# Rows of the stacked queries and keys seven partitions apart, and two loads issued later

## The chip, the cores and the metric

The program runs on the 8 cores of one Trainium2 chip. Each core works on one of the 8 sequences of the batch and the cores exchange nothing. The metric is device time in microseconds of the slowest core; before the change the median of 3 runs was 479.65 us.

## What is computed

Three attention layers and two mixtures of experts over a residual stream x (512 tokens of 256 features per core). All three attention layers have 16 heads of 16 features. Layers 0 and 2 attend to a context, layer 1 to its own tokens.

```python
x = x + tanh(g_xattn[0]) * L0_xattn(layernorm(x), ctx, ctx, mask)   # attention layer 0, with a key mask
x = x + tanh(g_ffn[0])   * L0_ffn(layernorm(x))                     # rmsnorm, attention layer 1, rmsnorm, 8 experts, top 2
x = x + tanh(g_xattn[1]) * L1_xattn(layernorm(x), ctx, ctx)         # attention layer 2
x = x + tanh(g_ffn[1])   * L1_ffn(layernorm(x))                     # 8 low-rank experts, top 2
...
scores = einsum('bnlh,bnph->bnlp', q, k) / sqrt(HEAD_DIM); attn = softmax(scores); out = einsum('bnlp,bnph->bnlh', attn, v)
```

## The kernel before

Each engine's instruction stream is written out by hand, one function an engine, with semaphores between them. TensorE (`block.tensor`) runs layer 0, layer 1, the experts, layer 2, the low-rank experts.

**Stacks.** To keep float32 accuracy, a query or key is split into a high and a low part. They are stacked along the partitions, so that one matmul sums high times high, high times low and low times high: `q_stack` and `k_stack` hold for each of 16 heads 128 partitions by 512 tokens. Partitions 0 to 47 are three blocks of 16 features (`Q_ORDER`, `K_ORDER` at line 44 say which part stands in which block); 48 and 49 (`FILL_ROW`, line 43) carry the mask; 126 and 127 (`MAX_ROW`) the negative row maxima; the partitions between are zeros in `q_stack`, so they add nothing. The projected parts lie in `qk_part`, with 64 partitions for the 16 features of the 4 heads of a group. A stack is filled by DMA from there: `load_stack` (line 367) issues, for one group of 4 heads and for Q or K, three transfers of 128 KB on SyncE's queue (SP). For group 0 of layers 0 and 1, two of the six go through GpSimd's queue instead (`stack_again`, line 495). A layer has 24 such transfers for its 4 groups.

**Steps.** `attention` of TensorE goes through steps of 64 units (16 heads by 4 tiles of 128 tokens). In step i it issues the *maximum matmul* of unit i (line 726, all rows up to 125), whose result VectorE reduces to a negative maximum per query (line 1190). 24 steps behind (`LAG`) comes the *second matmul* of unit i - 24 (line 742, all 128 rows, with the maxima in the last two), whose result ScalarE exponentiates (line 992); 8 steps later again the values are weighed (line 796). Three PSUM banks hold maximum results, so in the first 24 steps VectorE's reductions set the pace. From step 13 to 23 a step has an extra small matmul (line 758, `keep_clock`).

**Maximum rows.** When the 16 units of a group are reduced, VectorE splits their maxima into two parts, TensorE transposes them (task "N", line 653: step 18 for group 0, 34 for group 1), ScalarE (VectorE for group 3) copies them to `max_rows`, and SP sends these 16 KB into partitions 126 and 127 of the group's heads (`load_max`, line 396). The second matmul of the group's first unit (steps 24, 40, 56, 72) waits for it. So group 0 of a layer waits twice: for its six stack transfers at step 0, and for its maximum rows at step 24.

**SP's queue** is in order. In a layer it issues the stacks of groups 0 to 3, then the maximum rows of group 0, then the next layer's K, Q and V weights (256 KB each, line 365; GpSimd splits them into two parts, lines 543 and 545), in layer 0 expert 0 (1.5 MB, line 411), and then the maximum rows of groups 1 to 3; in layer 1 the other experts follow. The lines that matter stand here:

```python
            load_max(layer, 0)
            if layer + 1 < LAYERS:
                for kind in KINDS_W:
                    load_w(layer + 1, kind)
            if layer == 0:
                load_expert(0)
            for g in range(1, NG):
                load_max(layer, g)
```

Of the kernel before, what the change touches and what calls it, by code (L numbers as in the profile page):

```python
# [11 lines left out]
F32 = mybir.dt.float32  # L12
# [8 lines left out]
P = 128  # L21
CORES, S, D = 8, 512, 256
H, HD = 16, 16
NT, NC = S // P, D // P
GH = 4
NG = H // GH
# [13 lines left out]
DATA_HIGH_FIRST = ((0, 0), (1, 0), (0, 1))  # L40

FILL_ROW, MAX_ROW = 3 * HD, P - 2
Q_ORDER, K_ORDER = (0, 0, 1), (0, 1, 0)
FILL_AT = 64

# [43 lines left out]
def after(eng, sem, count):  # L90

    if count > 0:
        eng.wait_ge(sem, count)
# [81 lines left out]
def build(nc, ins, out_d):  # L175
# [10 lines left out]
    def x_act_of(task):  # L186
        return act_reads[x_index[task] + 1]

    def x_dve_of(task):
        return dve_reads[x_index[task] + 1]  # L190
# [128 lines left out]
    def tiles_of(dram):  # L319
        return dram.rearrange("(t p) d -> p t d", p=P)  # L320
# [22 lines left out]
    def e_pool_count(e, i):  # L343

        return sum(low_by_pool(*which) for which in SPLITS[:SPLIT_AT[e, i] + 1])

    def e_dve_count(e, i):
        return SPLIT_AT[e, i] + 1 - e_pool_count(e, i)
# [11 lines left out]
    @block.sync  # L360
    def _(sp):
        def load_w(layer, kind):
            m = KINDS_W.index(kind)
            after(sp, w_low, 3 * layer)
            sp.dma_start(w_raw[:, m], ins["att_w"][layer, m]).then_inc(w_loaded[kind], 16)

        def load_stack(layer, op, g):

            dst, order = ((q_stack, Q_ORDER), (k_stack, K_ORDER))[op]
            c, rows = g // (CH // GH), slice(GROUP * (g % (CH // GH)), GROUP * (g % (CH // GH)) + GROUP)  # L370
            task = (layer, "QK"[op], c)
            masked = op == 1 and layer == 0
            for part in range(2):
                if part == 0:
                    sp.wait_ge(*((k0_high, c + 1) if masked else (x_act, x_act_of(task))))
                else:
                    sp.wait_ge(*((k0_low, c + 1) if masked else (x_dve, x_dve_of(task))))
                for r in range(len(order)):
                    if order[r] == part and (layer, op, g, r) not in STACKED_BY_POOL:
                        sp.dma_start(dst[HD * r:HD * r + HD, GH * g:GH * g + GH, :].bitcast(F32),  # L380
                                     qk_part[rows, op, part, c, :].bitcast(F32)).then_inc(stack_loaded[g], 16)

        def load_fill(c, which):
            after(sp, exped, which * UNITS)
            rows = slice(FILL_ROW, FILL_ROW + 2)
            sp.dma_start(k_stack[rows, CH * c:CH * c + CH, :].bitcast(F32),
                         fill_rows[FILL_AT:FILL_AT + 2, which:which + 1, :].bitcast(F32).broadcast_to([2, CH, S])
                         ).then_inc(fill_loaded[c], 16)

        def set_ones(stack, row, heads, signal):  # L390

            count = heads.stop - heads.start
            sp.dma_start(stack[row:row + 2, heads, :].bitcast(F32),
                         fill_rows[FILL_AT:FILL_AT + 2, 2:3, :].bitcast(F32).broadcast_to([2, count, S])).then_inc(signal, 16)

        def load_max(layer, g):

            if g < NG - 1:
                sp.wait_ge(x_act, x_act_of((layer, "N", g)))
            else:  # L400
                sp.wait_ge(x_dve, x_dve_of((layer, "N", g)))
            sp.dma_start(q_stack[MAX_ROW:MAX_ROW + 2, GH * g:GH * g + GH, :].bitcast(F32),
                         max_rows.bitcast(F32)).then_inc(max_loaded[g], 16)

        def load_expert(e):
            if e >= 3:
                sp.wait_ge(e_low_pool, e_pool_count(e - 3, BLOCKS - 1))
                sp.wait_ge(e_low_dve, e_dve_count(e - 3, BLOCKS - 1))
            elif e >= 1:
                sp.wait_ge(pv_done, 2 * NG * NT)  # L410
            sp.dma_start(raw[e % 3], ins["exp_w"][e]).then_inc(raw_loaded[e % 3], 16)

        sp.dma_start(mask_b[:, :], ins["mask"]).then_inc(mask_loaded, 16)
        sp.dma_start(consts[:, 0:CONST_FIRST], ins["consts"][:, 0:CONST_FIRST]).then_inc(const_loaded, 16)
        sp.dma_start(x_res[:, :, :], tiles_of(ins["x"])).then_inc(x_loaded, 16)
        sp.dma_start(c_in[:, :, :], tiles_of(ins["ctx"])).then_inc(ctx_loaded, 16)
        for kind in KINDS_W:
            load_w(0, kind)
        sp.dma_start(consts[:, CONST_FIRST:], ins["consts"][:, CONST_FIRST:]).then_inc(rest_loaded, 16)
        for n in range(LAYERS):  # L420
            sp.dma_start(wo[:, n], ins["att_w"][n, 3]).then_inc(wo_loaded, 16)

        for layer in range(LAYERS):
            if layer == 0:

                sp.wait_ge(fill_made, 5)
                sp.wait_ge(k_set, 1)
                load_fill(0, 0)
                sp.wait_ge(q_set, 1)
                set_ones(q_stack, FILL_ROW, slice(0, CH), ones_set[0])  # L430
                for g in range(2):
                    load_stack(0, 1, g)
                    load_stack(0, 0, g)
                sp.wait_ge(k_set, 2)
                load_fill(1, 0)
                sp.wait_ge(q_set, 2)
                set_ones(q_stack, FILL_ROW, slice(CH, H), ones_set[1])
                for g in range(2, NG):
                    load_stack(0, 1, g)
                    load_stack(0, 0, g)  # L440
            elif layer == 1:
                for c in range(NC):
                    load_fill(c, 1)
                for g in range(NG):
                    load_stack(1, 0, g)
                    load_stack(1, 1, g)
            else:
                sp.wait_ge(y_made, E0 * NT)
                set_ones(k_stack, MAX_ROW, slice(0, H), k_ones_set)
                for g in range(2):  # L450
                    load_stack(2, 1, g)
                sp.wait_ge(q_set, 3)
                for g in range(NG):
                    if g >= 2:
                        load_stack(2, 1, g)
                    load_stack(2, 0, g)
            load_max(layer, 0)
            if layer + 1 < LAYERS:
                for kind in KINDS_W:
                    load_w(layer + 1, kind)  # L460
            if layer == 0:
                load_expert(0)
            for g in range(1, NG):
                load_max(layer, g)
            if layer == 1:
                for e in range(1, E0):
                    load_expert(e)
                sp.wait_ge(e_low_pool, e_pool_count(6, BLOCKS - 1))
                sp.wait_ge(e_low_dve, e_dve_count(6, BLOCKS - 1))
                sp.dma_start(raw0[:, 0:NC * FF], ins["lora_w"][0]).then_inc(lora_loaded, 16)  # L470
                sp.dma_start(raw0[:, NC * FF:2 * NC * FF], ins["lora_w"][1]).then_inc(lora_loaded, 16)
        stores = ((0, 2), (2, 3), (3, 4))
        for start, stop in stores:
            sp.wait_ge(out_made, stop)
            sp.dma_start(tiles_of(out_d)[:, start:stop, :], y_out[:, start:stop, :]).then_inc(out_stored, 16)
        sp.wait_ge(out_stored, 16 * len(stores))
# [3 lines left out]
    def _(pool):  # L480
# [14 lines left out]
        def stack_again(layer, op):  # L495

            dst, at = ((q_stack, 1), (k_stack, 2))[op]
            if (layer, op) == (0, 1):
                pool.wait_ge(k0_high, 1)
            else:  # L500
                pool.wait_ge(x_act, x_act_of((layer, "QK"[op], 0)))
            pool.dma_start(dst[HD * at:HD * at + HD, 0:GH, :].bitcast(F32),
                           qk_part[0:GROUP, op, 0, 0, :].bitcast(F32)).then_inc(again_loaded[layer][op], 16)

        pool.wait_ge(w_low, 3)
        for op in (1, 0):
            stack_again(0, op)
# [43 lines left out]
        for t in range(NT):  # L551
            pool.tensor_scalar(h_res[:, t, :], x_res[:, t, :], mean_var[:, t, 0:1], small[:, 2, t:t + 1],  # L552
                               ALU.subtract, ALU.mult).then_inc(kept, 1)
            if t == 1:
                for op in range(2):
                    stack_again(1, op)
# [834 lines left out]
```

## Time and profile before

| | before |
|---|---|
| median of 3 runs | 479.65 us (479.58 to 479.91) |
| profiled execution, span of the slowest core | 466.6 us (the page gives no other time of it) |
| spans of the 8 cores | 463.9 to 466.6 us |
| TensorE matmul busy | 421.8 us, 90% |
| VectorE, ScalarE, GpSimd busy | 301.6, 195.4 and 136.9 us |
| DMA | 29.34 MB, mean 63 GB/s |

The span runs from the first to the last instruction of the core. PE stands for TensorE's matmuls, PEld for its weight loads, DVE for VectorE, ACT for ScalarE, POOL for GpSimd, SPq for SyncE's queue. "ps L726" is a group of instructions by what it writes and its line in the kernel; a DMA is named by destination<-source. All times are us from the start of the span, unless marked ns. The share of the DMA engines can pass 1, where packets of one engine overlap.

### The profile page before, as it was taken

Reading aid. Unit: us, or ns where it says so; the run is one execution under the profiler, and the core shown is the slowest. Engines: PE = TensorE matmul, PEld = TensorE weight load, DVE = VectorE, ACT = ScalarE, POOL = GpSimd, SP = SyncE. Lnnn points to the kernel's source line nnn. Section 1 sums busy time; section 2 is a strip of 40 time slices with the busy share of each in tenths; the row PEclk is TensorE's granted clock in tenths of the full one; section 3 lists DMA queues with packets and bytes.
Section 4 is the critical chain, followed back from the end, with each engine's and each line's share of the span. In section 5 each row is a group of like instructions: output and inputs, shape, how many; then the busy total and the mean of one; then the engine's idle time right before and its main releaser. Section 6 shows DMA issues by size and latency. Waiting matters only on the chain.

```text
span 466.6 us, 6155 instructions; the slowest of 8 cores (463.9 to 466.6 us)
## 1 busy us (share of the span) xinstructions
PE 421.8 (90%) x2274; PEld 305.2 (65%) x2274; DVE 301.6 (65%) x577; ACT 195.4 (42%) x358; POOL 136.9 (29%) x103
## 2 busy tenths in 40 slices
PE   5488599999866999999899999999989699999996
PEld 5375465546655645477688888888879375553766
DVE  6936778723557787145867777777767499871445
ACT  1330067774300776845533234223212117678242
POOL 6653540000500400043445456455246500000002
PEclk9687979999979899999899999999999769999998
DMA  7249920000399100061023123210201990000001
GB/s 192 98 71 121 175 117 0 2 3 7 53 121 132 38 1 2 3 194 78 17 119 135 42 94 136 94 44 1 90 1 49 121 109 1 3 0 4 0 2 45
DMA packets 11140, 29.34 MB, mean 63 GB/s; under 512 B 1670, under 2 KB 3462, under 8 KB 10086
## 3 DMA queue, kind: packets, MB, share of 16 engines
q1 hardware_dynamic: 10918, 28.42, 29.0%
q0 software_dynamic: 192, 0.52, 0.8%
q8 instruction: 18, 0.29, 0.3%
q14 instruction: 12, 0.10, 0.1%
HBM read 18.52 MB, written 0.52 MB: 41 GB/s over the span
## 4 chain that ended last, share of the span: by engine, by line
PE 77%; DVE 9%; DMA 8%; issue 2%; ACT 2%; SPq 0%; POOL 0%; DVEq 0%
PE ps L815 17%; PE ps L726 12%; PE ps L742 11%; PE ps L832 10%; PE ps L796 10%; PE ps L758 4%; DMA q_stack<-gates_t 4%; DMA q_stack<-qk_part 3%; DVE neg_max L1190 2%; PE ps L631 2%; DMA k_stack<-qk_part 1%; PE ps L618 1%; PE ps L660 1%; PE ps L780 1%; PE ps L868 1%
## 5 line engine op out<-in xcount | busy, mean ns | idle before, releaser
L1190 DVE TENSOR_REDUCE neg_max<-ps 128x1 f32<-128x512 f32 x192 | 120.1, 682 | 39.0 <-PE ps L726 38.5
L992 ACT ACTIVATE probs<-ps 128x512 f32<-128x512 f32 x192 | 101.4, 599 | 49.4 <-PE ps L742 48.5
L726 PE MATMUL ps<-k_stack,q_stack 126*128 126x512 f32 x192 | 91.4, 504 | 13.8 <-DMA q_stack<-qk_part 7.7
L742 PE MATMUL ps<-q_stack,k_stack 128*128 128x512 f32 x192 | 75.9, 431 | 9.0 <-DMA q_stack<-gates_t 9.0
L726 PEld LDWEIGHTS ps<-k_stack,q_stack 126*128 126x128 f32 x192 | 41.3, 217 | 49.8 <-DVE neg_max L1190 26.0
L742 PEld LDWEIGHTS ps<-q_stack,k_stack 128*128 128x128 f32 x192 | 36.6, 197 | 31.7 <-ACT probs L992 15.8
L1019 ACT ACTIVATE o_t<-ps 128x512 f32<-128x512 f32 x32 | 19.1, 597 | 84.0 <-PE ps L815 84.0
L796 PE MATMUL ps<-probs,v_aug 128*32 128x512 f32 x384 | 51.1, 605 | 0.6 <-ACT probs L992 0.6
L815 PE MATMUL ps<-x_part,k_stack 128*128 128x512 f32 x192 | 47.2, 395 | 0.0
L815 PE MATMUL ps<-x_part,q_stack 128*128 128x512 f32 x192 | 46.6, 392 | 0.0
L758 PE MATMUL ps<-consts 128*128 128x128 f32 x254 | 39.6, 297 | 5.0 <-DMA consts<-in_consts 5.0
L758 PEld LDWEIGHTS ps<-consts 128*128 128x128 f32 x254 | 39.0, 213 | 6.9 <-DMA consts<-in_consts 5.0
L815 PEld LDWEIGHTS ps<-x_part,k_stack 128*128 128x128 f32 x192 | 35.7, 192 | 6.8
L815 PEld LDWEIGHTS ps<-x_part,q_stack 128*128 128x128 f32 x192 | 35.1, 188 | 7.2 <-ACT x_part L928 0.2
L832 PE MATMUL ps<-q_stack 128*128 128x256 f32 x128 | 26.5, 290 | 2.3 <-DVE q_stack L1261 2.3
L593 POOL TENSOR_TENSOR k_stack<-probs,q_stack 128x512 fp32r<-128x512 f32 x2 | 3.0, 1516 | 84.3 <-ACT q_stack L1036 84.3
L832 PE MATMUL ps<-k_stack,qk_part 128*128 128x256 f32 x192 | 25.2, 283 | 1.3 <-POOL qk_part L574 1.3
L832 PEld LDWEIGHTS ps<-k_stack,qk_part 128*128 128x128 f32 x192 | 24.7, 191 | 2.4 <-POOL qk_part L574 1.5
L832 PEld LDWEIGHTS ps<-q_stack 128*128 128x128 f32 x128 | 21.7, 197 | 3.3 <-issue 2.7
L563 POOL TENSOR_TENSOR q_stack<-raw,q_stack 128x512 fp32r<-128x512 f32 x6 | 8.4, 1430 | 42.8 <-ACT q_stack L968 42.8
L552 POOL TENSOR_SCALAR h_res<-x_res,mean_var,small 128x256 f32<-128x256 f32 x4 | 4.8, 1214 | 53.7 <-DVE x_norm L1078 53.6
L1275 DVE TENSOR_TENSOR o_raw<-o_t,ps 128x512 f32<-128x512 f32 x16 | 11.0, 687 | 14.8 <-PE ps L815 14.8
(170 smaller groups left out, 586.1 us busy)
## 6 DMA issues: line engine op xcount, KB each, us to landing
probs<-in_exp_w SPq DMA_DIRECT2D x5, 1536.0 KB, 7.5
raw<-in_exp_w SPq DMA_DIRECT2D x3, 1536.0 KB, 8.2
k_stack<-qk_part SPq DMA_DIRECT2D x34, 128.0 KB, 7.9
q_stack<-qk_part SPq DMA_DIRECT2D x34, 128.0 KB, 8.6
w_raw<-in_att_w SPq DMA_DIRECT2D x9, 256.0 KB, 7.5
raw<-in_lora_w SPq DMA_DIRECT2D x2, 512.0 KB, 3.9
wo<-in_att_w SPq DMA_DIRECT2D x3, 256.0 KB, 8.0
x_res<-in_x SPq DMA_DIRECT2D x1, 512.0 KB, 7.0
```

What stands on the lines that cost most here:

```text
L563: pool.tensor_tensor(e_part[n % 2][1][:, block_cols(i)], raw[n % 3][:, block_cols(i)], e_part[n % 2][0][:, block_cols(i)].bitcast(F32), AL ...
L631: last = pe.matmul(out, w_part[wp][:, m, c, tile(i)], data[ap][:, c, :], start=n == 0, stop=n == 5)
L726: pe.matmul(ps[:, M_BANKS[i % len(M_BANKS)], :], q_stack[0:MAX_ROW, h, t * P:t * P + P], k_stack[0:MAX_ROW, h, :], start=True, stop=True). ...
L742: pe.matmul(ps[:, E_BANK[e], :], k_stack[:, GH * g + j, kt * P:kt * P + P], q_stack[:, GH * g + j, :], start=True, stop=True).then_inc(kq_ ...
L758: pe.matmul(ps[:, PV_BANKS[0], 0:P], ident, ident, start=True, stop=True)
L796: last = pe.matmul(ps[VW * j:VW * j + VW, PV_BANKS[g], :], v_aug[:, kt, GH * g + j, :], probs[:, at % 3, j, :], start=kt == 0, stop=kt == ...
L815: last = pe.matmul(dst[:, f % 2, :], part(e, wp, which)[:, c * FF + f * P:c * FF + f * P + P], x_part[ap][:, c, :], start=k == 0, stop=k == 5)
L832: last = pe.matmul(ps_y[:, t % 2, 0:D], hid_part[e % 2][ap][:, f, t * P:t * P + P], part(e, wp, 2)[:, f * D:f * D + D], start=k == 0, stop ...
L992: act.activation(probs[:, at % 3, e % GH, :], ps[:, E_BANK[e], :], ACT.Exp, scale=SCALE).then_inc(exped, 1)
L1019: act.activation(silu[:, f % 2, :], ps_g[:, f % 2, :], ACT.Silu).then_inc(silu_made, 1)
L1190: dve.tensor_reduce(neg_max[:, n // 16 % 2, t, j:j + 1], ps[:, M_BANKS[i % len(M_BANKS)], :], AX.X, ALU.max, negate=True).then_inc(maxed, 1)
L1275: dve.tensor_tensor(hid[f % 2][:, :], silu[:, f % 2, :], ps_u[:, f % 2, :], ALU.mult)
```

## The change

The rows of a stack's block move from 16 neighbouring partitions to every seventh partition: copy r of feature d goes to partition r + 7 d, so that the three copies use partitions 0 to 107. The mask rows move to partitions 3 and 4, which no copy uses. In SP's queue the maximum rows of group 1 are issued ahead of the next layer's weights, and expert 0 is issued behind the last group's maximum rows.

```diff
-FILL_ROW, MAX_ROW = 3 * HD, P - 2
+FILL_ROW, MAX_ROW = 3, P - 2
+ROW_STEP = 7
...
-                        sp.dma_start(dst[HD * r:HD * r + HD, GH * g:GH * g + GH, :].bitcast(F32),
+                        sp.dma_start(dst[r:r + ROW_STEP * (HD - 1) + 1:ROW_STEP, GH * g:GH * g + GH, :].bitcast(F32),
                                      qk_part[rows, op, part, c, :].bitcast(F32)).then_inc(stack_loaded[g], 16)
...
             load_max(layer, 0)
+            load_max(layer, 1)
             if layer + 1 < LAYERS:
                 for kind in KINDS_W:
                     load_w(layer + 1, kind)
+            for g in range(2, NG):
+                load_max(layer, g)
             if layer == 0:
                 load_expert(0)
-            for g in range(1, NG):
-                load_max(layer, g)
...
-            pool.dma_start(dst[HD * at:HD * at + HD, 0:GH, :].bitcast(F32),
+            pool.dma_start(dst[at:at + ROW_STEP * (HD - 1) + 1:ROW_STEP, 0:GH, :].bitcast(F32),
                            qk_part[0:GROUP, op, 0, 0, :].bitcast(F32)).then_inc(again_loaded[layer][op], 16)
```

## Rows read from the trace of the kernel before

**Rows 1.** The page: span, and the chain that ended last, by engine.
```profile
span 466.6 us, 6155 instructions; the slowest of 8 cores (463.9 to 466.6 us)
...
PE 77%; DVE 9%; DMA 8%; issue 2%; ACT 2%; SPq 0%; POOL 0%; DVEq 0%
```

**Rows 2.** TensorE's waits: line waited for, us in total, times, longest.
```profile
PE ps L742 <- DMA q_stack<-gates_t: 9.0, 3, 4.8
PE ps L726 <- DMA q_stack<-qk_part: 7.7, 2, 4.4
...
PE ps L726 <- DMA k_stack<-qk_part: 5.6, 1, 5.6
```

**Rows 3.** The chain in order of time: start, us, what (a DMA: issue to landing).
```profile
30.11 6.76 DMA q_stack<-qk_part
...
51.24 7.47 DMA q_stack<-gates_t
...
125.00 6.81 DMA k_stack<-qk_part
...
144.98 6.54 DMA q_stack<-gates_t
...
364.01 5.05 DMA q_stack<-qk_part
...
382.86 2.41 DMA q_stack<-gates_t
```

**Rows 4.** Stretches: length, busy us of each engine, PEclk, DMA share, GB/s.
```profile
58.00:60.00 2.00, 1.25 (x3) 1.05 (x4) 0.00 (x0) 0.41 (x1) 0.67 (x2) 0.50 0.99 411
130.00:132.00 2.00, 0.14 (x1) 0.14 (x1) 0.00 (x0) 0.00 (x0) 0.00 (x0) 0.50 1.12 128
...
357.50:358.00 0.50, 0.50 (x7) 0.50 (x6) 0.50 (x3) 0.00 (x0) 0.00 (x0) 1.00 0.69 213
370.00:376.00 6.00, 6.00 (x11) 2.61 (x10) 6.00 (x11) 0.00 (x0) 1.71 (x1) 0.50 1.10 120
```

**Rows 5.** SP's queue in order of time: start, us, line, out<-in, count.
```profile
68.50 0.67 SPq L402 DMA_DIRECT2D q_stack<-gates_t  x1
...
136.03 1.88 SPq L380 DMA_DIRECT2D k_stack<-qk_part  x3
```

**Rows 6.** Stack transfers of SP (L380), then of GpSimd (L502): issue to landing.
```profile
DMA to landing us min/median/max: 3.3/8.3/15.2
...
L502 POOL DMA_DIRECT2D k_stack<-qk_part x2: 512/614/716, 28.7 to 124.5; - x2
...
DMA to landing us min/median/max: 4.2/4.9/5.7
```

**Rows 7.** Single instructions in order of time: start, us, engine, line [idle before<-releaser].
```profile
30.57 3.03 PE L641 MATMUL ps<-w_part,c_part 128*128 128x256 f32 x24
...
58.75 0.80 PE L742 MATMUL ps<-q_stack,k_stack 128*128 128x512 f32 x1 [4.77 <-DMA q_stack<-gates_t]
...
63.79 1.30 POOL L545 TENSOR_TENSOR w_part<-w_raw,w_part 128x512 fp32r<-128x512 f32 x1
...
65.17 1.07 PE L796 MATMUL ps<-probs,v_aug 128*32 128x512 f32 x8
...
71.41 0.39 PE L742 MATMUL ps<-q_stack,k_stack 128*128 128x512 f32 x1
...
120.58 5.69 PE L631 MATMUL ps<-x_part,w_part 128*128 128x512 f32 x24 [0.23 <-ACT x_part L928]
...
151.57 0.50 PE L742 MATMUL ps<-q_stack,k_stack 128*128 128x512 f32 x1 [3.90 <-DMA q_stack<-gates_t]
...
157.29 1.06 PE L796 MATMUL ps<-probs,v_aug 128*32 128x512 f32 x8
...
365.53 0.75 DVE L1112 SCALAR_TENSOR_TENSOR qk_part<-ps,consts,qk_part 128x512 fp32r<-128x512 f32 x1 [0.60 <-ACT qk_part L932]
...
389.94 1.07 PE L796 MATMUL ps<-probs,v_aug 128*32 128x512 f32 x8
```

## The prediction

> **What bounds it now.** I read the page's head first, then TensorE's waits, then the chain in order of time, then stretches and single rows around what that chain names. The span is 466.6 us and 77% of its chain is TensorE, so only what keeps TensorE still, or slow, is worth anything [rows 1]. The waits name it: 9.0 us for the maximum rows (q_stack<-gates_t) and 7.7 + 5.6 us for the stacks (q_stack and k_stack<-qk_part), three of each over the three layers, 22.3 us together [rows 2].
>
> In the chain each layer shows the same pair: the last stack transfer of head group 0 (6.76, 6.81, 5.05 us to landing), and some 14 us later the maximum rows of group 0 (7.47, 6.54, 2.41 us) [rows 3]. The reader is to see why these land so late. While the stacks load, the DMA engines are fully busy (share 1.10 to 1.12) at 120 to 128 GB/s; the same engines at share 0.99 move 411 GB/s when weights come from HBM [rows 4]. A layer's 24 stack transfers of 128 KB are 3.15 MB, some 25 us at that rate. The maximum rows, in layer 1 issued 20 us after group 0's last stack, queue behind what is left of groups 1 to 3 [rows 3]. So the backlog of stacks makes both waits.
>
> A third loss hangs on them. After the stops the granted clock is 0.50, the lower level of 1.2 GHz, where TensorE had stood or run thinly [rows 4]. From the landing of the maximum rows to the first weighing of values takes 65.17 - 58.71 = 6.46 us in layer 0 and 157.29 - 151.52 = 5.77 in layer 1, but 389.94 - 385.27 = 4.67 in layer 2, which hardly stopped [rows 3, 7].
>
> **The seven-apart rows.** Sixteen partitions in a block become sixteen spread over 0 to 107; bytes, row length, count of issues and matmul rows stay. No row shows a stepped destination, so the rate is bounded: below by 120 GB/s (nothing gained), above by 411 GB/s (a load over 128 partitions) [rows 4]. For a value near the top speaks that the stacks start faster than they go on: 213 GB/s at share 0.69 in layer 2's first half microsecond [rows 4], so reading qk_part is not what holds them to 120. Something fills behind, and the block of sixteen written is what the three stack copies share. I take 209 GB/s, the pace of issue: SP needs 1.88 us for three transfers, 0.63 us each [rows 5].
>
> Terms, layer by layer:
> - *Layer 0, start of the maximum matmuls.* Now 30.11 + 6.76 = 36.87. An unhindered stack transfer landed in 3.3 us at best, a POOL one in 4.2 [rows 6]; the smallest transfer, the 16 KB rows of layer 2, in 2.41 [rows 3]. I take 3.0, nearest the 3.3 less part of its own transfer: 33.1. The value projections keep TensorE until 33.60 [rows 7], so that is next in line: 3.3 us gained.
> - *Layer 1.* 125.00 + 3.0 = 128.0 instead of 131.81: 3.8 us (3.1 if POOL's transfer, issued at 124.5 [rows 6], needs its 4.2; 4.4 at 2.41).
> - *Layer 2.* 364.01 + 3.0 = 367.0 instead of 369.06: 2.1 us. VectorE's last piece of Q ends at 365.53 + 0.75 = 366.28 [rows 7], which caps this at 2.8.
> - *Maximum rows.* TensorE was ready at 58.75 - 4.77 = 53.98, 2.74 us after their issue at 51.24; in layer 1 at 147.67, 2.69 after 144.98 [rows 3, 7]. Unhindered, at most 2.41. Stack issue in layer 1 ends at 137.91 [rows 5], so at 209 GB/s the last stack lands near 140.3, before the rows, 3.8 us earlier than now, are issued at 141.2. So 4.8 and 3.9 us go, and nothing is late in their place: VectorE's reductions before them have the same distance. Layer 2's 0.4 I leave, bound 0 to 0.4.
> - *Clock after the stop.* 6.46 - 4.67 = 1.8 and 5.77 - 4.67 = 1.1 us.
> - *Clock in the maximum phase.* Now partly 0.50: in layer 2 for 370 to 376 [rows 4]. With the idle gone it may hold. From the landing of group 0's last stack to the rows' issue the three layers need 14.4, 13.2 and 13.8 us [rows 3]; were all as short as 13.2 it would give 1.8, and VectorE sets the pace there (busy 6.00 of 6.00 in layer 2), so nothing is the other end. I take 1.0.
>
> Sum: 3.3 + 4.8 + 1.8 in layer 0, 3.8 + 3.9 + 1.1 in layer 1, 2.1 in layer 2, and 1.0: **21.8 us**.
>
> **The moved issues.** Rows of group 1 go ahead of the next layer's three weight loads and of expert 0; the loads wait at SP behind the wait for group 1's rows, rows of groups 2 and 3 behind the loads' issue (1.5 us, long before they are due), expert 0 behind the last group's rows. By the backlog reading this alone is worth little: in layer 0 411 GB/s of weights comes only when the stacks are through [rows 4]. POOL splits layer 0's loads until 65.09 now. Issued behind group 1's rows, which were at 68.50 and come about 10 us earlier, they land near 61, so POOL ends near 67, and layer 1's first projection reads the weights at 120.58 [rows 5, 7]: over 40 us of cover, and the cost is nothing; POOL's next work waits for the layer's end anyhow. Layer 1's loads are for layer 2, later still. Expert 0, behind layer 0's last rows, is first read after layer 1's attention, so past 157.29 [rows 7]: nothing too. The fill rows only move to partitions 3 and 4. One place is thin: group 1's rows, issued at 68.50, feed a matmul at 71.41, 2.91 us later, 0.5 over 2.41, and now weights follow them closely [rows 5, 7].
>
> Against which time: the profiled execution spans 466.6 us; its whole time is not on the page. The runs' median, 479.65, is 13.05 above the span, which I keep. 479.65 - 21.8 = **457.8 us**.
>
> **Rivals.**
> 1. *The spread does not raise the rate*, because the limit is elsewhere (reading, or a per-transfer cost): the backlog stays, only the order changes. For it: layer 2, with no weight loads behind its rows, landed them in 2.41 us, which could be read as the loads' absence; against: its stacks had begun earlier and were nearly through. Gain 0 to 1.2 us: about 479.
> 2. *Half the effect*, 150 GB/s: layer 1's stacks last 21 us, until about 144.8; the rows land near 146 against TensorE ready at 143.9: 2 us of stop back there, 0.5 in layer 0, 0.7 in each start, 1 of clock: 457.8 + 5.6 = 463.4. Speaks for it: two sides of one memory in each transfer.
> 3. *Weights delay group 1's rows* at the thin place: 768 KB at 411 GB/s is 1.9 us, less 0.5 of margin, in two layers: 2.8 back, 460.6. Against: the rows are first in each queue.
> 4. *Slower: SP's issue of a stepped destination.* If SP builds sixteen separate rows, an issue may cost twice 0.63 us. The maximum rows stand behind 22 of them on SP's in-order queue. SP has 144.98 - 137.91 = 7 us of slack there, 0.3 us an issue, so beyond about 0.9 us each SP sets the rows. At 1.26 us, layer 1's rows would land near 125.00 + 1.9 (three issues before it) + 19 x 1.26 + 2.4 = 153.2 instead of 151.5, layer 0's likewise; layer 2's, with 18 issues in the stretch, near 364.01 + 1.3 + 16 x 1.26 + 2.4 = 387.9 instead of 385.3: +1.7, +1.7, +2.6, about 485.7. For it: nothing beyond the absence of such a row; against: a descriptor moves one 2 KB piece either way.
>
> **How the numbers follow.** A difference of 0.2%, about 1 us, is what a measurement here can tell. Forecast 0.74, rival 2 0.08, rival 3 0.08, rival 1 0.06, rival 4 0.04. The range takes the low ends: landings at 2.41 (0.6 + 0.6 more), the maximum phase at 1.8 (0.8 more), layer 2's 0.4, which make 455.4, and as much again for clock I can't see: 453. Up: POOL's 4.2 (0.7), nothing in the maximum phase (1.0), the clock staying low after the stop (2.9), or rivals 2 and 3: 464.5. Faster 0.91 (the forecast, rivals 2 and 3, and a little of rival 1), same 0.05, slower 0.04.
>
> **What would show it.** Right: stretches of stack loading near 200 GB/s instead of 120; the stacks' median landing of 8.3 us [rows 6] down to 3 to 4; TensorE's 9.0 us for gates_t under 1, the two stack waits from 13.3 to about 4; granted clock 1.00 when the second phase starts. Wrong: SP issues longer than 0.63 us; 120 GB/s still; a new TensorE wait for gates_t at a layer's second group; a POOL or ScalarE wait for w_raw or raw that reaches TensorE.

## The result and the profile after

The changed kernel took 460.63 us (median of 4 runs, 460.05 to 478.88) against 479.62 us before (479.15 to 479.91): a ratio of 0.960, with an interval of 0.958 to 0.962, or 19.0 us less. In the execution at 478.88 two cores had a lower granted clock than the rest; the ratio leaves it out. The forecast was 457.8 us with a range of 453.0 to 464.5. The profiled execution of after took 461.16 us, and its slowest core spans 459.3.

The page's span and chain by engine, which answer to [rows 1], and its row of the granted clock in 40 slices:

```profile
span 459.3 us, 6155 instructions; the slowest of 8 cores (454.9 to 459.3 us)
...
PEclk9688888888878888899899999999999879999998
...
PE 83%; DVE 9%; DMA 4%; issue 2%; ACT 2%; SPq 0%; POOL 0%; DVEq 0%
```

DMA fell from 8% of the chain to 4%, TensorE rose from 77% to 83%. New is the long line of 8s, broken by one 7, from the third slice to the seventeenth; it is looked at below. TensorE's waits of after, which answer to [rows 2], and the page's row of the second matmuls (busy us, mean ns | idle before them):

```profile
PE ps L728 <- DMA q_stack<-qk_part: 2.2, 2, 1.8
PE ps L728 <- DMA k_stack<-qk_part: 2.0, 1, 2.0
```

```profile
L744 PE MATMUL ps<-q_stack,k_stack 128*128 128x512 f32 x192 | 78.0, 443 | 0.2 <-DMA q_stack<-gates_t 0.2
```

The wait for the maximum rows is gone (9.0 us before, 0.2 now), the two waits for stacks fell from 13.3 to 4.2. The DMAs in the chain of after, which answer to [rows 3], and the landings of SP's and then of GpSimd's stack transfers, with SP's issue of 34 of them (min/median/max ns), against [rows 6]:

```profile
29.48 4.23 DMA q_stack<-qk_part
...
122.79 3.67 DMA k_stack<-qk_part
...
359.82 2.35 DMA q_stack<-qk_part
...
375.68 2.23 DMA q_stack<-gates_t
```

```profile
L381 SPq DMA_DIRECT2D k_stack<-qk_part x34: 546/584/1228, 27.5 to 367.3; - x34
...
DMA to landing us min/median/max: 2.3/2.5/4.2
...
DMA to landing us min/median/max: 3.0/3.4/3.9
```

A stack transfer that landed after 8.3 us lands after 2.5, and the maximum rows of layers 0 and 1 have left the chain. An issue takes SP 584 ns in the median (K stacks), against 599 ns for the same issues before: the stepped destination is no dearer. Stretches of after (length, busy us of PE, PEld, DVE, ACT, POOL, then granted clock, DMA share, GB/s), against [rows 4]:

```profile
34.00:36.00 2.00, 1.69 (x5) 0.72 (x4) 1.66 (x3) 0.00 (x0) 1.77 (x6) 0.81 0.75 209
54.00:64.00 10.00, 10.00 (x49) 4.82 (x49) 7.20 (x13) 6.36 (x12) 1.70 (x2) 0.81 0.30 82
126.00:128.00 2.00, 1.50 (x8) 1.37 (x9) 0.84 (x2) 0.00 (x0) 0.00 (x0) 0.81 0.75 226
128.00:130.00 2.00, 2.00 (x8) 1.50 (x8) 2.00 (x4) 0.38 (x1) 0.00 (x0) 0.51 0.85 222
365.00:367.00 2.00, 2.00 (x5) 1.02 (x4) 2.00 (x4) 0.00 (x0) 1.92 (x2) 0.50 0.74 204
```

The stacks move at 204 to 226 GB/s instead of 120 to 128, and the DMA engines' share is 0.74 to 0.85 instead of 1.10 to 1.12: they now wait for SP's issues. In two points the profile is not what was forecast. The granted clock is 0.81 where the second phase begins (54 to 64), a level between 0.50 and 1.00 that no row read before the prediction shows, and at the start of layer 1's and layer 2's maximum matmuls it is 0.50 still.

### The profile page after: what moved, and what is told of

Read it like the earlier page. It is cut to its first block, busy times and chain, and to the rows that moved or that the text cites. A ratio compares the mean times of both kernels' runs of the same rounds, so it can differ in the third digit from the quotient of the medians.

```text
span 459.3 us, 6155 instructions; the slowest of 8 cores (454.9 to 459.3 us)
## 1 busy us (share of the span) xinstructions
PE 433.1 (94%) x2274; PEld 310.2 (68%) x2274; DVE 300.3 (65%) x577; ACT 198.5 (43%) x358; POOL 136.9 (30%) x103
## 4 chain that ended last, share of the span: by engine, by line
PE 83%; DVE 9%; DMA 4%; issue 2%; ACT 2%; SPq 0%; POOL 0%; DVEq 0%
PE ps L817 18%; PE ps L728 13%; PE ps L744 11%; PE ps L798 11%; PE ps L834 10%; PE ps L760 5%; DVE neg_max L1192 2%; PE ps L633 2%; DMA q_stack<-qk_part 1%; PE ps L662 1%; PE ps L782 1%; PE ps L655 1%; PE ps L620 1%; PE ps L643 1%; PE ps L773 1%
## 5 line engine op out<-in xcount | busy, mean ns | idle before, releaser
L994 ACT ACTIVATE probs<-ps 128x512 f32<-128x512 f32 x192 | 104.0, 599 | 46.3 <-PE ps L744 45.3
L728 PE MATMUL ps<-k_stack,q_stack 126*128 126x512 f32 x192 | 92.6, 508 | 5.3 <-DMA q_stack<-qk_part 2.2
L744 PE MATMUL ps<-q_stack,k_stack 128*128 128x512 f32 x192 | 78.0, 443 | 0.2 <-DMA q_stack<-gates_t 0.2
L798 PE MATMUL ps<-probs,v_aug 128*32 128x512 f32 x384 | 56.7, 667 | 0.4 <-ACT probs L994 0.4
L744 PEld LDWEIGHTS ps<-q_stack,k_stack 128*128 128x128 f32 x192 | 38.9, 209 | 23.3 <-ACT probs L994 18.0
L760 PE MATMUL ps<-consts 128*128 128x128 f32 x254 | 41.3, 306 | 5.1 <-DMA consts<-in_consts 5.1
L760 PEld LDWEIGHTS ps<-consts 128*128 128x128 f32 x254 | 41.0, 222 | 7.0 <-DMA consts<-in_consts 5.1
L798 PEld LDWEIGHTS ps<-probs,v_aug 128*32 128x32 f32 x384 | 7.8, 111 | 19.6 <-ACT probs L994 14.6
L1277 DVE TENSOR_TENSOR fill_f<-o_t,ps 128x512 f32<-128x512 f32 x16 | 11.0, 686 | 14.4 <-PE ps L817 14.4
```

The lines of the kernel that those rows point to most:

```text
L728: pe.matmul(ps[:, M_BANKS[i % len(M_BANKS)], :], q_stack[0:MAX_ROW, h, t * P:t * P + P], k_stack[0:MAX_ROW, h, :], start=True, stop=True). ...
L744: pe.matmul(ps[:, E_BANK[e], :], k_stack[:, GH * g + j, kt * P:kt * P + P], q_stack[:, GH * g + j, :], start=True, stop=True).then_inc(kq_ ...
L760: pe.matmul(ps[:, PV_BANKS[0], 0:P], ident, ident, start=True, stop=True)
L798: last = pe.matmul(ps[VW * j:VW * j + VW, PV_BANKS[g], :], v_aug[:, kt, GH * g + j, :], probs[:, at % 3, j, :], start=kt == 0, stop=kt == ...
L994: act.activation(probs[:, at % 3, e % GH, :], ps[:, E_BANK[e], :], ACT.Exp, scale=SCALE).then_inc(exped, 1)
L1277: dve.tensor_tensor(hid[f % 2][:, :], silu[:, f % 2, :], ps_u[:, f % 2, :], ALU.mult)
```

## The experiments

The experiments ran on three chips, and the kernels of one group share a chip and its runs of the kernel before. "Before" is 470.86 us on the first of these chips, 479.43 on the second, 479.44 on the third.

### First chip: what lies around the span, the two halves of the change, and a smaller step

**The kernel before, unchanged.** The forecast had set 13.05 us between the profiled span and the median aside as a constant.

> The kernel before, once more, to see why its median stands 13 us above its profiled span while the changed kernel's stands 2 us above. Theory A (the timed executions of the kernel before are not at the clock of its profiled one: they run a stretch below full clock that the profile of before did not show): spans of 476 to 478 us in the runs at 479, mean granted clock near 0.90 or below against 0.94, and time minus span 2 us in each. Theory B (13 us lie around the span of this kernel): spans of 466 us in runs at 479.

It took 470.88 us, a ratio of 1.000 (0.999 to 1.001), and the profiled execution 471.03 us with a slowest span of 469.2. So about 2 us lie around a span, not 13. This chip ran the kernel in 471 us, so what made the 479.6 it cannot show; the third chip does. TensorE's waits were those of [rows 2] (9.1, 7.7 and 5.6 us).

**The spread alone**, with the old order of issue.

```diff
             load_max(layer, 0)
-            load_max(layer, 1)
             if layer + 1 < LAYERS:
...
-            for g in range(2, NG):
-                load_max(layer, g)
             if layer == 0:
                 load_expert(0)
+            for g in range(1, NG):
+                load_max(layer, g)
```

> Rows seven apart, SP's order as before. Theory of the prediction (the backlog of stacks makes both waits, the order is worth nothing): 460 to 462 us, the whole gain of 19 us, TensorE's wait for gates_t under 1 us, stacks landing in 2.5 us in the median, maximum rows of group 0 in 2.2 to 2.5 us although the weights follow them. Rival (weights behind the rows hold them, so the order counts): gates_t waits of 2 us and more in layers 0 and 1 and 464 us or more.

448.56 us, ratio 0.952 (0.951 to 0.953): 22.3 us less. The slowest core's waits and a stretch of its stack loading:

```profile
PE ps L727 <- DMA q_stack<-qk_part: 2.6, 2, 1.8
PE ps L727 <- DMA k_stack<-qk_part: 2.6, 1, 2.6
```

```profile
126.00:128.00 2.00, 2.00 (x14) 1.71 (x13) 2.00 (x5) 0.39 (x1) 0.00 (x0) 1.00 0.81 223
```

**The order alone**, with the old blocks of 16 partitions.

```diff
-FILL_ROW, MAX_ROW = 3, P - 2
-ROW_STEP = 7
+FILL_ROW, MAX_ROW = 3 * HD, P - 2
...
-dst[r:r + ROW_STEP * (HD - 1) + 1:ROW_STEP, GH * g:GH * g + GH, :]
+dst[HD * r:HD * r + HD, GH * g:GH * g + GH, :]
```

> The new order in SP's queue, rows in blocks of 16 as before. Theory of the prediction: 478.5 to 480 us against 479.6, stacks still at 120 GB/s, gates_t wait still 8 to 9 us in total. Rival (the loads hold the rows): the gates_t waits of 4.8 and 3.9 us go, 468 to 471 us.

469.77 us, ratio 0.997 (0.996 to 0.998): 1.1 us less. The maximum rows are waited for 7.7 us instead of 9.1 (8 to 9 had been expected), the stacks as long as before, and they still load at the old rate:

```profile
134.00:136.00 2.00, 2.00 (x12) 1.40 (x11) 2.00 (x4) 0.62 (x2) 0.00 (x0) 1.00 1.09 128
```

**Rows three apart** instead of seven, with the new order.

```diff
-FILL_ROW, MAX_ROW = 3, P - 2
-ROW_STEP = 7
+FILL_ROW, MAX_ROW = 3 * HD, P - 2
+ROW_STEP = 3
```

> Rows three apart in partitions 0 to 47 (mask rows back at 48 and 49), new order. Theory of ports (four rows of a block of 16 share one way into the memory; three apart, three rows share the fullest, seven apart two): stack stretches between 120 and 210 GB/s, about 150 to 180, median landing of a stack 2.7 to 5 us against 8.3 and 2.5, and a time within 3 us of the changed kernel's 460.6. Rival (only a spread over the whole height counts, as partitions below 64 stay one half): 120 to 130 GB/s and a time near 478.

453.51 us, ratio 0.963 (0.961 to 0.964): 17.4 us less. This is nearly rival 2 of the prediction made by hand: its 150 GB/s is there, with the DMA engines full, and its landings lie between the two kernels'.

```profile
132.00:134.00 2.00, 2.00 (x12) 1.61 (x12) 2.00 (x5) 0.00 (x0) 0.00 (x0) 1.00 1.07 154
...
DMA to landing us min/median/max: 2.8/5.5/8.6
```

The stacks cost 4.8 and 3.9 us of wait, the maximum rows none; rival 2 had put 2.5 us on the rows and less on the starts. Three steps, three rates: 1 apart 110 to 128 GB/s at share 1.1, 3 apart 141 to 159 at 1.1, 7 apart 200 to 237 with the engines not full. Where the rows go sets the rate; the source, the bytes and the pieces stayed the same.

### Second chip: which stacks matter, and the clock

**The whole change.** It was run again because -22.3 us for a half and -19.0 for the whole do not fit on one chip.

> The changed kernel once more, beside the kernel before on this chip. Theory A (the gain is the spread's, the new order adds nothing, and its profiled execution of 461 us lost time to a granted clock of 0.81 in 30 to 192 us that belongs to the chip or the moment, not to the change): 21 to 23 us under the kernel before, as with the spread alone (22.3), and no 0.81 in the attention stretches unless the kernel before has it too. Theory B (the new order costs something on top of the spread, or the change brings the 0.81 about): 17 to 19 us under the kernel before, with 0.81 in the attention layers and without it in those of the kernel before.

460.1 us, ratio 0.959 (0.957 to 0.962): 19.3 us less, with 0.81 granted from 30 to 127 us and from 130 to 192.

**Only group 0's stacks spread**; groups 1 to 3 in blocks.

```diff
-FILL_ROW, MAX_ROW = 3, P - 2
+FILL_ROW, MAX_ROW = 52, P - 2
...
-dst[r:r + ROW_STEP * (HD - 1) + 1:ROW_STEP, GH * g:GH * g + GH, :]
+(dst[r:r + ROW_STEP * (HD - 1) + 1:ROW_STEP, GH * g:GH * g + GH, :] if g == 0 else dst[HD * r:HD * r + HD, GH * g:GH * g + GH, :])
```

> Only the stacks of head group 0 spread (mask rows at 52 and 53), groups 1 to 3 in blocks of 16, new order. By the prediction's terms the starts of the maximum phase come earlier (3.3 + 3.8 + 2.1 us) with the clock of that phase (1.0), but 18 transfers at 120 GB/s (20 us) still stand before the maximum rows: about 8 to 12 us under the kernel before, with 2 to 9 us of gates_t waits left. If the starts were all that counts, 20 us or more under; if they count nothing, within 2 us of it.

467.25 us, some 12 less than before (medians of few executions, without an interval). The start is as early as with the whole change, but the maximum rows are late again:

```profile
PE ps L744 <- DMA q_stack<-gates_t: 7.2, 3, 3.3
PE ps L728 <- DMA q_stack<-qk_part: 3.3, 2, 2.3
PE ps L728 <- DMA k_stack<-qk_part: 2.6, 1, 2.6
```

**Only groups 1 to 3 spread**: the same edit with `g > 0`, and GpSimd's two transfers back in blocks.

> The reverse: group 0 in blocks of 16, groups 1 to 3 spread. By the prediction's terms the starts stay late (k and q waits of 10 to 13 us in total), and the maximum rows' waits (8.7 us) go with the clock after them (2.9): about 9 to 12 us under the kernel before, gates_t waits under 1 us. Together with the run before it the two should make the changed kernel's gain, within 3 us.

467.86 us, ratio 0.975 (0.973 to 0.978): 11.6 us less, the mirror image. The wait for maximum rows is gone, the start is late:

```profile
PE ps L728 <- DMA q_stack<-qk_part: 6.3, 2, 3.5
PE ps L728 <- DMA k_stack<-qk_part: 4.9, 1, 4.9
```

So the backlog has two prices, as the prediction read it: group 0's stacks hold the start, those of groups 1 to 3 hold the maximum rows. The two halves together, some 24 us, are 4.5 above the whole's 19.3, more than the 3 us that had been allowed, so they overlap; what each counts twice was not taken apart. This run also shows what the change leaves covered. Group 0's slow blocks let spread transfers pile up behind them, and then the engines are full, and no longer wait for SP; in the second row only stack transfers were under way:

```profile
36.00:38.00 2.00, 1.37 (x4) 0.76 (x4) 1.04 (x2) 0.00 (x0) 0.77 (x2) 0.81 1.04 275
...
134.00:136.00 2.00, 2.00 (x9) 1.88 (x8) 1.70 (x3) 0.12 (x1) 0.00 (x0) 0.50 1.07 278
```

Rows seven apart can take some 278 GB/s, here with transfers of groups 1 and 2 under way together, which read different halves of `qk_part` (partitions 64 to 127 and 0 to 63). The 204 to 226 of the changed kernel is SP's pace.

**Extra small matmuls from step 2** instead of 13, so that TensorE stays busy through the start of the maximum phase.

```diff
-WARM_STEPS = range(13, LAG)
+WARM_STEPS = range(2, LAG)
```

> The changed kernel with the small extra matmuls from step 2 instead of step 13. Theory (the clock at 0.50 in the maximum phase of layer 2 costs what the matmuls of steps 20 to 24 lose, 1 us, as VectorE sets the pace before): 0 to 2 us under the changed kernel, granted clock 1.00 over layer 2's maximum phase. Rival (the extra matmuls lengthen a step beyond VectorE's 0.6 us, or draw the 0.81 level): 1 to 5 us over it.

464.46 us, ratio 0.969 (0.967 to 0.970): 4.4 us slower than the change without them. In layer 0's maximum phase TensorE is now full where VectorE was; the stretch here, and then in the changed kernel:

```profile
36.00:46.00 10.00, 10.00 (x54) 9.04 (x53) 8.82 (x15) 0.77 (x2) 5.68 (x9) 0.81 0.56 165
```

```profile
36.00:46.00 10.00, 9.27 (x37) 6.94 (x37) 9.60 (x17) 0.77 (x2) 6.51 (x8) 0.81 0.59 167
```

At 0.81 the extra matmuls no longer fit beside VectorE's work: TensorE has 10.00 of 10.00 us, VectorE falls from 9.60 to 8.82. From the first maximum matmul to the first second matmul this makes 0.8 us in layer 0 (15.88 to 16.68) and 1.0 in layer 1 on most cores (15.58 to 16.57); the rest of the 4.4 us was not traced. Cores that went without the level spanned 442.7 to 446.0 us here and 441.9 to 445.2 with the whole change, so the price is smaller there.

### Third chip: the two orders side by side, and a trace of before at 0.81

**The kernel before**, one execution.

> The kernel before, for a trace of it beside the other three on one chip. Theory A (the time of the kernel before differs from chip to chip through the granted clock, 470.9 us on one and 479.5 us on another): time less span stays about 2 us here too, and if the time is near 479 the rows show 0.81 over part of the attention layers or a mean clock near 0.895; if it is near 471, a mean clock near 0.94 and no 0.81 in the layers. Theory B (a fixed 13 us lies around the span in some runs): the span is near 466 whatever the time. Stack waits stay at some 9, 8 and 5.6 us in both.

480.04 us with a slowest span of 478.2 and a clock of 0.894 to 0.896 on all eight cores. It shows 0.81 as well, so this level does not come with the change. What differs is how much of the work it covers. Core 0 of before, and below it core 0 of the whole change on this chip:

```profile
180.00:186.00 6.00, 6.00 (x33) 2.65 (x32) 4.38 (x10) 3.59 (x7) 0.00 (x0) 0.81 0.02 5
186.00:192.00 6.00, 6.00 (x28) 3.48 (x32) 4.51 (x8) 3.94 (x8) 0.00 (x0) 0.83 0.00 0
192.00:198.00 6.00, 6.00 (x36) 3.21 (x29) 3.96 (x9) 3.74 (x7) 0.00 (x0) 1.00 0.00 1
```

```profile
180.00:186.00 6.00, 6.00 (x30) 2.62 (x29) 1.16 (x2) 3.72 (x7) 0.00 (x0) 0.81 0.01 3
186.00:192.00 6.00, 6.00 (x31) 2.71 (x31) 1.37 (x3) 4.35 (x9) 0.00 (x0) 0.84 0.01 3
192.00:198.00 6.00, 5.79 (x38) 2.26 (x38) 0.00 (x0) 4.76 (x10) 0.14 (x1) 1.00 0.00 0
```

0.81 ends just before 192 us in both. For before, layer 1's attention then has some 20 us left; for after, 4.

**The spread alone, again**, now beside the whole change.

> Rows seven apart with the old order of issue, now on the same chip as the whole change. Theory A (the spread is all of the gain; with the backlog gone the order of issue is worth nothing): equal to the whole change within 0.5 us, and 19 to 22 us below the kernel before. Rival B (the order adds its 1 us on top): the whole change is about 1 us faster. Rival C (the new order costs something where rows of group 1 and weights meet): spread alone is 1 to 3 us faster than the whole change, as its 448.6 against 460.1 on different chips could be read.

461.45 us, ratio 0.963 (0.961 to 0.964).

**The whole change, a third time.**

> The whole change. By theory A: -22 us where the attention layers show a granted clock of 1.00 (the time of the kernel before near 471 us), -19 where they show 0.81 (the time of the kernel before near 479.5). If it is -19 with a clock of 1.00, the 3 us lost are not the clock's, and the term sizes were wrong.

461.21 us, ratio 0.962 (0.960 to 0.963). The two differ by 0.2 us, well inside the intervals: once the spread is there, the order is worth nothing that can be measured. Its 1.1 us showed only while the backlog was there. The 448.56 us on the first chip came with that chip's clock, which hardly showed 0.81 in the attention layers.

**No extra small matmuls.** They feed nothing, so nothing of the computation is left out.

```diff
-WARM_STEPS = range(13, LAG)
+WARM_STEPS = range(LAG, LAG)
```

> The whole change without the 11 small matmuls that keep TensorE active in steps 13 to 23 of each attention layer; they feed nothing, so the output stays. Theory A (after the change TensorE hardly stops before the second matmuls, so these small matmuls are worth little): within 1 us of the whole change. Rival B (the clock falls to 0.50 by the end of the maximum phase and the second phase starts slow): 2 to 5 us slower, first weighing over 6 us after the maximum rows. Rival C (less activity keeps the 0.81 level away, where the chip has it): 1 to 4 us faster, with 0.81 for less than the 160 us that the whole change showed.

461.31 us, ratio 0.961 (0.960 to 0.963): 0.1 us from the whole change. The clock does fall without them (0.61 from 46 to 50 us), but no time is lost by it. In the profiled execution die 0 had 0.81 in both layers and die 1 did not; since some cores went without it in executions of the whole change and of before too (they are set out below), this run does not show that fewer matmuls keep the level away.

Beside the whole change on the same chip, no version was faster by more than the measurement is uncertain.

## Why the prediction came out as it did

**The backlog makes both waits.** Shown. Rows three apart, group 0 alone and groups 1 to 3 alone each move the wait that the reading gives them, and the order alone moves 1.1 us, inside the 0 to 1.2 that rival 1 gave it.

**The rate.** 209 GB/s was taken, as the pace of SP's issue; 204 to 226 was measured with the engines at 0.74 to 0.85. The block of sixteen rows written was what held it to 120.
**The waits**, on the first chip, where the layers ran at the clock of the profile that the forecast was made from: the starts of the maximum matmuls gave 13.3 - 5.2 = 8.1 us for 9.2 forecast (3.3 + 3.8 + 2.1), the maximum rows 9.1 us less at most 0.2 for 8.7. The landing of 3.0 us that was taken for group 0's last stack was too short: in the chain of after it is 4.23 us in layer 0 and 3.67 in layer 1 (2.35 in layer 2), about as long as the slowest of SP's and GpSimd's landings (4.2 and 3.9) and not as their medians of 2.5 and 3.4.

**The clock** was 3.9 us in the forecast (1.8 + 1.1 + 1.0). On the first chip the median moved by 22.3 us; less 8.1 and 8.9 that leaves 5.3, while the profiled spans (469.2 and 448.9, 20.3 apart) leave 3.3. So the sum, 21.8 us, was about met there by the spread alone, with a miss of 1.1 at the starts and of some 0.6 down to 1.4 up in the clock. One of its terms was too large: from the first second matmul to the first weighing the slowest cores of that chip took 6.19 and 5.71 us before and 5.17 and 5.18 after (layers 0 and 1), which is 1.5 us where 1.8 + 1.1 were forecast, as 5.2 and not layer 2's 4.67 was what the full clock gave. By the same two traces the phase of the maximum matmuls, less its wait, gave some 1.8 us where 1.0 was forecast, which makes up for part of that. The two come to the 3.3 us that the spans leave.

**The step that failed** is the last one: "The runs' median, 479.65, is 13.05 above the span, which I keep." Nothing of that kind lies around the span, only some 2 us. The other 11 were the clock: an execution of 480.04 us on the third chip spans 478.2 and runs the attention layers at 0.81, while the profiled one of 466.6, on which the terms rest, did not. It was the profile of another clock. At 0.81 the change is worth 18.2 to 19.3 us instead of the 21.8 that were subtracted. The level itself can be set apart on one chip, as on the second and third some cores went without it in some executions. Their spans (us, mean of the cores; granted clock over the span 0.93 and more without the level, 0.89 to 0.92 with it; cores below 0.85 left out):

| | second chip, with 0.81 | without | third chip, with 0.81 | without |
|---|---|---|---|---|
| before | 476.2 (70 cores) | 465.1 (10) | 476.3 (78) | 464.7 (10) |
| the whole change | 457.3 (44) | 443.5 (4) | 457.6 (44) | 443.3 (4) |
| less by | 18.9 | 21.6 | 18.8 | 21.4 |

So where the clock of the profile holds, the whole change gives nearly the 21.8 us of the sum, and the level takes some 2.6 of them. That a level which the prediction had not seen took so little, and that the time stayed in the range with this step missed, is luck.

Why the change gives less at 0.81, in layer 1 (start us of its first maximum matmul, of its first second matmul, of its last group of weighings). The first chip, before and with the spread alone:

```profile
131.53 1.65 PE L726 MATMUL ps<-k_stack,q_stack 126*128 126x512 f32 x3 [5.57 <-DMA k_stack<-qk_part]
151.21 0.50 PE L742 MATMUL ps<-q_stack,k_stack 128*128 128x512 f32 x1 [3.86 <-DMA q_stack<-gates_t]
...
199.41 1.06 PE L796 MATMUL ps<-probs,v_aug 128*32 128x512 f32 x8 [0.20 <-ACT probs L992]
```

```profile
119.37 0.96 PE L727 MATMUL ps<-k_stack,q_stack 126*128 126x512 f32 x3 [2.56 <-DMA k_stack<-qk_part]
134.04 0.40 PE L743 MATMUL ps<-q_stack,k_stack 128*128 128x512 f32 x1
...
181.88 1.07 PE L797 MATMUL ps<-probs,v_aug 128*32 128x512 f32 x8 [0.20 <-ACT probs L993]
```

The third chip, before and with the whole change:

```profile
139.99 1.22 PE L726 MATMUL ps<-k_stack,q_stack 126*128 126x512 f32 x2 [4.92 <-DMA k_stack<-qk_part]
159.67 0.79 PE L742 MATMUL ps<-q_stack,k_stack 128*128 128x512 f32 x1 [3.05 <-DMA q_stack<-gates_t]
...
211.09 1.06 PE L796 MATMUL ps<-probs,v_aug 128*32 128x512 f32 x8 [0.20 <-ACT probs L992]
```

```profile
126.70 1.08 PE L728 MATMUL ps<-k_stack,q_stack 126*128 126x512 f32 x3 [1.94 <-DMA k_stack<-qk_part]
142.36 0.49 PE L744 MATMUL ps<-q_stack,k_stack 128*128 128x512 f32 x1
...
195.53 1.07 PE L798 MATMUL ps<-probs,v_aug 128*32 128x512 f32 x8 [0.21 <-ACT probs L994]
```

The maximum phase of layer 1 shrinks from 19.68 to 14.67 us at full clock, from 19.68 to 15.66 at 0.81: 1.0 us less gain. The second phase goes from 48.20 to 47.84 us on the first chip but grows from 51.42 to 53.17 on the third, since almost all of it now falls ahead of 192 us: 2.1 us less. Layer 0 gives some of these 3.1 us back: the start of layer 1 is 12.2 us earlier on the first chip, 13.3 on the third. By the end of layer 1 the gain is 17.5 against 15.6 us. That the change moves work into the 0.81 stretch is read from these rows of two chips; no kernel here turned the level off.

**The rivals.** 1, only the order counts: out, with -1.1 against -22.3 us. 2, half the rate: this is what rows three apart did, and seven apart did not. 3, weights delay group 1's rows: TensorE waited for maximum rows 0.2 us in all, so no. 4, SP's issue twice as long: out, at 584 ns. And the moved weight loads and expert 0 cost nothing that shows: no wait for them reached TensorE, and the two orders tie.

## What to carry to other kernels

Where the DMA engines are full and yet move far less than in another stretch of the same trace, look at which partitions a transfer writes; spreading a block of rows over the partitions raised the rate here from about 125 to over 200 GB/s at no price in issue time, as the stack of a matmul does not care which rows it uses. One backlog can make several waits, so count those that hang on it before pricing any of them alone, and expect a reordering that only goes round the backlog to be worth nothing once it is gone. Before a span is compared with a median, check that both are of the same granted clock: here the 13 us between them were taken for a constant, and all but 2 of them were the clock.

## What the hardware showed that was not expected

There is a granted clock between the two levels, 0.81 of full speed. On two chips and in the first comparison most profiled executions had it on all eight cores from about 30 to 192 us, over both attention layers, in before and after alike. It ended near 192 us, with TensorE busy for nearly every us around that moment (the third chip's rows above); why it ended there is open. After TensorE's stop at the start of layer 1 the clock fell to 0.50 and came back to 0.81, not to 1.00. On the first chip it showed only for a few us to 16 us at a time, on some cores near 34 us and among the experts, mostly on one die. The same kernel takes 470.9 us there and 479.5 elsewhere. The Trainium skill, "TensorE: Matmul & The Clock Gate", section "Seeing it yourself", tells of a peak-current limit that takes a whole die to 13/16 of the clock (1.95 GHz), a third state beside the two. The level agrees, 0.81 being 13/16. That it holds for a whole die agrees with the two dies of the last experiment (granted clock averaged over the span):

```profile
die 0 (median of its cores): 458.0 us, clock 0.902
die 1 (median of its cores): 442.6 us, clock 0.965
```

It does not agree with the run of the earlier small matmuls, where cores 6 and 7 went without it and cores 4 and 5 of the same die had it (in executions of the whole change, too, two cores of a die went without it):

```profile
core 4: 462.4 us, clock 0.910
core 5: 460.1 us, clock 0.915
core 6: 442.7 us, clock 0.985
core 7: 445.5 us, clock 0.977
```

Here the slowest core sets the time, so a core that goes without the level is some 12 to 20 us early and gains the kernel nothing.
